# Causal convolution of a Mamba block moved from VectorE into TensorE's input projection

### Which function is being tuned?

```python
def _mamba(x, inW, cw, cb, xpW, dtW, dtb, Alog, Dp, outW):
    xz = x @ inW.T
    u, z = jnp.split(xz, 2, axis=-1)                 # 256 channels each
    uc = causal depthwise convolution of u with cw   # 4 taps per channel
    u = jax.nn.silu(uc + cb)
    xdbl = u @ xpW.T
    dtr, Bm, Cm = jnp.split(xdbl, [R, R + S], axis=-1)   # R = 8, S = 16
    dt = jax.nn.softplus(dtr @ dtW.T + dtb)
    A = -jnp.exp(Alog)
    # for every time: h = exp(dt * A) * h + (dt * u) * B ;  y = sum over S of h * C
    y = y + u * Dp
    y = y * jax.nn.silu(z)
    return y @ outW.T
```

### Which lines change?

The four taps are folded into the weights of the u projection: for each of the 8 parameter sets, w_taps[:, k, d] = in_W[:, d] * conv_w[d, k] is made once at the start and kept in DRAM, and the u projection becomes four matmuls that accumulate over shifted views of the padded normalised input. The 8 convolution operations a unit on VectorE go. The projection weights have one buffer instead of two. The sum matmuls of a state come one step after its product instead of two, and both stand between the first and the second piece of the step; the pieces of u are spread over steps 8, 10, 12 and 14, those of z come at 15 and 16, and the final norm is at step 23 where it was at step 11.

```diff
-        SUM_LAG = 2
+        SUM_LAG = 1
...
-        hnT = scratch([P, T])
-        u_pad = scratch([P, HALVES, T + 2 * PAD])
+        hn_pad = scratch([P, T + 2 * PAD])
+        hnT = hn_pad[:, PAD:PAD + T]
...
-        proj = hnT[0:XP, :]
+        proj = scratch([XP, T])
+        t_one = scratch([P, T])
+        t_rest = scratch([P, T])
...
-        w_in = scratch([P, 2, 2 * DIN])
-        w_xp = scratch([P, 2, HALVES, XP])
-        w_dt = scratch([RANK, 2, DIN])
-        w_out = scratch([P, 2, HALVES, C])
-        t_one = u_pad[:, 0, PAD:PAD + T]
-        t_rest = u_pad[:, 1, PAD:PAD + T]
+        w_taps = scratch([P, TAPS, DIN])
+        w_gate = scratch([P, DIN])
+        w_xp = scratch([P, HALVES, XP])
+        w_dt = scratch([RANK, DIN])
+        w_out = scratch([P, HALVES, C])
...
-        T_CONV = T_U + 1
-        T_Z = T_U + 3
-        T_FIN = T_Z - 1
-        T_SILU = T_CONV + HALVES * TAPS - 1
+        T_Z = T_U + 7
+        T_SILU = T_Z + 2
         T_XPROJ = T_SILU + 2
         T_DT = (T_XPROJ + 2, PER_UNIT)
         HEAD_UNIT = 5
+        T_FIN = T_DT[0] + 2
...
-                if t in (T_U, T_U + 1):
-                    found += [("u", n + 1, 2 * (t - T_U) + g) for g in range(2)]
+                if t in (T_U, T_U + 2, T_U + 4, T_U + 6):
+                    found.append(("u", n + 1, (t - T_U) // 2))
...
+        def mamba_weights_tensor(pe):
+            for n in range(UNITS):
+                if n >= 2:
+                    pe.wait_ge(taps_made, n - 1)
+                for k in range(TAPS):
+                    for h in range(HALVES):
+                        at = k * DIN + h * P
+                        last = nc.tensor.matmul(tap_bank(n)[:, at:at + P], col(n, CONV_W + h * TAPS + k).to_broadcast([P, P]), ident[:, :],
+                                                start=True, stop=True)
+                last.then_inc(taps_spread, 1)
...
+            for n in range(UNITS):
+                sp.dma_start(staged(n), a[tag + "_in_W"][layer][:, 0:DIN]).then_inc(taps_staged, 16)
+            for n in range(UNITS):
+                sp.wait_ge(taps_made, n + 1)
+                sp.dma_start(tap_rows[n], rw_k2[:, n % HC2, :]).then_inc(taps_stored[n % HC2], 16)
...
+            dve.wait_ge(taps_staged, 16 * UNITS)
+            for n in range(UNITS):
+                dve.wait_ge(taps_spread, n + 1)
+                if n >= HC2:
+                    dve.wait_ge(taps_stored[n % HC2], 16 * (n // HC2))
+                nc.vector.tensor_tensor(rw_k2[:, n % HC2, :].rearrange("p (k d) -> p k d", k=TAPS),
+                                        staged(n).unsqueeze(1).to_broadcast([P, TAPS, DIN]),
+                                        tap_bank(n).rearrange("p (k d) -> p k d", k=TAPS), ALU.mult).then_inc(taps_made, 1)
...
+            def tap_proj(n, k, taps):
+                h, g = divmod(k, 2)
+                if taps[0] == 0:
+                    pe.wait_ge(m_in_loaded, 32 * (n + 1))
+                    for c in range(2):
+                        pe.wait_ge(*read_mark("turn", n, c))
+                    piece("u", n, k)
+                for tap in taps:
+                    at = (tap if n % 2 == 0 else 2 * PAD - tap) + g * BANK
+                    last = nc.tensor.matmul(work("u", n, k), w_taps[:, tap, h * P:(h + 1) * P], hn_pad[:, at:at + BANK],
+                                            start=(tap == 0), stop=(tap == TAPS - 1))
+                if taps[-1] == TAPS - 1:
+                    last.then_inc(work_ready, 1)
...
-                if q >= SUM_LAG:
-                    sum_states(q - SUM_LAG, 0)
+                if pieces and pieces[0][0] == "u":
+                    tap_proj(n + 1, pieces[0][2], range(0, 2))
+                    for g in range(2):
+                        sum_states(q - SUM_LAG, g)
+                    tap_proj(n + 1, pieces[0][2], range(2, TAPS))
+                    continue
                 for p in pieces[0:1]:
                     make(*p)
                 if q >= SUM_LAG:
-                    sum_states(q - SUM_LAG, 1)
+                    for g in range(2):
+                        sum_states(q - SUM_LAG, g)
                 for p in pieces[1:]:
                     make(*p)
...
-                act.activation(u_pad[:, h, PAD + g * BANK:PAD + (g + 1) * BANK], work("u", n, k), ACT.Copy).then_inc(read_of("u", n, k), 1)
+                act.activation(u[:, 2 * (n % 2) + h, cols[g]], work("u", n, k), ACT.Copy).then_inc(read_of("u", n, k), 1)
...
-                    if t in (T_U, T_U + 1):
-                        for g in range(2):
-                            u_out(n + 1, 2 * (t - T_U) + g)
+                    if t in (T_U + 1, T_U + 3, T_U + 5, T_U + 7):
+                        u_out(n + 1, (t - T_U) // 2)
...
-            def convolve(n, h, k):
...
-                if k == 0:
-                    step = nc.vector.tensor_scalar(half, source, weight, None, ALU.mult)
-                else:
-                    step = nc.vector.scalar_tensor_tensor(half, source, weight, half, ALU.mult, ALU.add)
...
-                if more and T_CONV <= t < T_CONV + HALVES * TAPS:
-                    convolve(n + 1, *divmod(t - T_CONV, TAPS))
```

More of the change, by code:

```diff
@@ L948, in macaron_kernel @@
         skip_diag = scratch([P, 2, P])
-        w_in = scratch([P, 2, 2 * DIN])
-        w_xp = scratch([P, 2, HALVES, XP])
-        w_dt = scratch([RANK, 2, DIN])
-        w_out = scratch([P, 2, HALVES, C])
-        t_one = u_pad[:, 0, PAD:PAD + T]
-        t_rest = u_pad[:, 1, PAD:PAD + T]
+        w_taps = scratch([P, TAPS, DIN])
[3 more added lines that the diff above has]
+        w_out = scratch([P, HALVES, C])
+        unit_tag = [("L1_attn_" + ("fw", "bw")[n % 2], n // 2) for n in range(UNITS)]
         slot_bank = [psum[:, 0:T], psum[:, T:2 * T]]
         y_bank = psum[:, 2 * T:3 * T]
+        tap_rows = nc.dram_tensor("tap_rows", (UNITS, P, TAPS * DIN), F32, kind="Internal").ap()
         bc_rows = nc.dram_tensor("bc_rows", (2, 2 * STATE, T), F32, kind="Internal").ap()
@@ L964, in macaron_kernel @@
         m_begun = sem("m_begun")
-        m_weights = [sem("m_weights_fw"), sem("m_weights_bw")]
+        taps_staged = sem("taps_staged")
+        taps_spread = sem("taps_spread")
+        taps_made = sem("taps_made")
+        taps_stored = [sem(f"taps_stored{k}") for k in range(HC2)]
+        m_in_loaded = sem("m_in_loaded")
+        m_low_loaded = sem("m_low_loaded")
+        m_out_loaded = sem("m_out_loaded")
         m_chain = sem("m_chain")
@@ L974, in macaron_kernel @@
         work_read = [sem("work_read_even"), sem("work_read_odd")]
-        conv_ready = sem("conv_ready")
         u_ready = sem("u_ready")
@@ L1055, in pieces_at @@
             if other is not None and other[0] == "final":
-                if t == T_FIN + 3:
+                if t == T_FIN + 5:
                     found += [("final", other[1:], g) for g in range(2)]
-                if t == T_FIN + 4:
+                if t == T_FIN + 6:
                     found += [("merge", other[1:], g) for g in range(2)]
@@ L1092, in residual, with staged, tap_bank @@
             return res_in[:, :, :] if n % UNITS < 2 else res[:, n % 2, :, :]
+        def staged(n):
+            return (rw_mk, rw_mv)[n // 4][:, (n % 4) * DIN:(n % 4 + 1) * DIN]
+        def tap_bank(n):
+            return psum[:, (4 + 2 * (n % 2)) * BANK:(6 + 2 * (n % 2)) * BANK]
+        def mamba_weights_tensor(pe):
+            pe.wait_ge(ident_ready, 2)
+            pe.wait_ge(m_col_loaded, 64)
+            for n in range(UNITS):
[7 more added lines that the diff above has]
+                last.then_inc(taps_spread, 1)
         def mamba_weights_sync(sp):
@@ L1098, in mamba_weights_sync @@
             sp.dma_start(merge_b[:, :], a["L1_attn_merge_b"].rearrange("(o c) -> o c", o=1)).then_inc(m_col_loaded, 16)
+            for n in range(UNITS):
+                tag, layer = unit_tag[n]
+                sp.dma_start(staged(n), a[tag + "_in_W"][layer][:, 0:DIN]).then_inc(taps_staged, 16)
+            for n in range(UNITS):
+                sp.wait_ge(taps_made, n + 1)
+                sp.dma_start(tap_rows[n], rw_k2[:, n % HC2, :]).then_inc(taps_stored[n % HC2], 16)
         def mamba_weights_pool(pool):
@@ L1119, in mamba_sync, with load_in, load_low, load_out @@
         def mamba_sync(sp):
-            def load(n):
-                d, layer, tag = n % 2, n % UNITS // 2, "L1_attn_" + ("fw", "bw")[n % 2]
-                sp.dma_start(w_in[:, d, :], a[tag + "_in_W"][layer]).then_inc(m_weights[d], 16)
-                xp = a[tag + "_xproj_W"][layer].rearrange("(h p) r -> p h r", p=P)
[L1124 to L1127, removed]
+            def load_in(n):
+                tag, layer = unit_tag[n % UNITS]
+                if n > 0:
+                    sp.wait_ge(work_ready, place["z", n - 1, 3] + 1)
+                sp.dma_start(w_taps[:, :, :], tap_rows[n % UNITS].rearrange("p (k d) -> p k d", k=TAPS)).then_inc(m_in_loaded, 16)
```

(89 more changed lines are left out.)

### What does the profiler show before the change?

The page is one execution under the profiler, slowest core; times in us unless marked ns, Lnnn a source line. Parts: engine busy times, 40 slices in busy tenths (PEclk is TensorE's granted clock), DMA queues, the critical chain, the costliest instruction groups (busy, mean ns, idle before and its releaser), DMA issues.

```text
span 12509.7 us, 98440 instructions
## 1 busy us (share of the span) xinstructions
PE 9038.2 (72%) x27707; PEld 4462.4 (36%) x27707; DVE 10127.4 (81%) x11113; ACT 7579.7 (61%) x9119; POOL 6120.8 (49%) x2671
## 2 busy tenths in 40 slices
PE   4444599977777777777776777777677677777999
PEld 3322367742222223222222222222222222224776
DVE  7766832249999999999999999999999999995222
ACT  1222233357777777777777777777777777774333
POOL 0000000027667676676776767677676776763000
PEclk7666699988888888888888888888888888888999
DMA  1000000027777777777777777777777777773000
GB/s 33 0 0 0 0 0 0 0 93 256 250 247 254 252 249 250 253 250 248 256 252 249 251 254 250 250 255 251 248 253 250 250 253 253 251 250 133 0 0 13
DMA packets 679384, 2207.06 MB, mean 176 GB/s; under 512 B 105081, under 2 KB 140090, under 8 KB 679018
## 3 DMA queue, kind: packets, MB, share of 16 engines
q1 hardware_dynamic: 679018, 2203.03, 51.4%
HBM read 2190.16 MB, written 12.58 MB: 176 GB/s over the span
## 4 chain that ended last, share of the span: by engine, by line
DVE 61%; PE 24%; issue 11%; ACT 3%; DVEq 1%; SPq 0%; POOL 0%; DMA 0%; ACTq 0%; POOLq 0%
DVE arena L1616 25%; DVE psum L1606 17%; PE psum L840 8%; PE psum L830 7%; DVE arena L1583 4%; PE psum L1260 2%; DVE arena L1598 2%; DVE arena L1592 2%; PE psum L1203 2%; DVE stats L1556 1%; DVE arena L1524 1%; PE psum L1258 1%; DVE arena L1581 1%; DVEq L1615 1%; DVE arena L124 1%
## 5 line engine op out<-in xcount | busy, mean ns | idle before, releaser
L1468 POOL TENSOR_TENSOR arena<-arena 128x1024 f32<-128x1024 f32 x2048 | 5369.8, 2625 | 2551.5 <-DVE arena L1616 1556.0
L1260 PE MATMUL psum<-arena,ident 128*128 128x512 f32 x8192 | 4578.5, 682 | 1716.0 <-POOL arena L1468 1712.9
L1616 DVE TENSOR_TENSOR_SCAN arena<-arena,psum 128x1024 f32<-128x1024 f32 x2048 | 4681.1, 2286 | 258.6 <-DVE psum L1606 3.9
L1382 ACT ACTIVATE psum<-arena 128x1024 f32<-128x1024 f32 x2048 | 2098.4, 1025 | 2033.4 <-DVE arena L1616 2030.0
L1260 PEld LDWEIGHTS psum<-arena,ident 128*128 128x128 f32 x8192 | 1572.6, 210 | 4271.8 <-POOL arena L1468 2749.6
L1606 DVE TENSOR_TENSOR psum<-arena,psum 128x1024 f32<-128x1024 f32 x2048 | 2487.2, 1214 | 33.0 <-ACT psum L1382 30.5
L1375 ACT ACTIVATE arena<-arena,m_col 128x1024 f32<-128x1024 f32 x2048 | 2323.0, 1137 | 4.2 <-POOL arena L1494 1.9
L884 ACT ACTIVATE arena<-psum,b 128x512 f32<-128x512 f32 x1024 | 700.7, 687 | 1109.4 <-PE psum L830 1107.0
L1476 POOL TENSOR_TENSOR arena<-arena,minus_one 128x8 f32<-128x8 f32 x88 | 18.2, 207 | 2696.6 <-DVE arena L1565 2696.6
L792 DVE SCALAR_TENSOR_TENSOR arena<-psum,route,arena 128x128 f32<-128x128 f32 x1024 | 286.9, 344 | 1153.0 <-PE psum L840 1146.5
L840 PEld LDWEIGHTS psum<-arena 128*128 128x128 f32 x8192 | 985.6, 198 | 164.0 <-issue 105.1
(11 more groups left out here) (194 smaller groups left out, 8572.9 us busy)
## 6 DMA issues: line engine op xcount, KB each, us to landing
arena<-bc_rows SPq DMA_DIRECT2D x4096, 512.0 KB, 4.6
arena<-in_L_attn_fw_in_W_dram SPq DMA_DIRECT2D x32, 256.0 KB
arena<-in_L_attn_bw_in_W_dram SPq DMA_DIRECT2D x32, 256.0 KB
bc_rows<-arena SPq DMA_DIRECT2D x64, 128.0 KB, 1.9
x<-in_L_attn_x_dram SPq DMA_DIRECT2D x8, 512.0 KB, 7.2
arena<-in_L_ffn_w_dram SPq DMA_DIRECT2D x2, 2048.0 KB, 8.9
arena<-in_L_attn_fw_out_W_dram SPq DMA_DIRECT2D x32, 128.0 KB
arena<-in_L_attn_bw_out_W_dram SPq DMA_DIRECT2D x32, 128.0 KB
```

Source lines behind the costliest of these rows:

```text
L1260: last = nc.tensor.matmul(y_bank[:, cols[g]], ident[:, :], prod[:, q % BUFS, cols[g]], start=False, stop=(s == STATE - 1))
L1382: act.activation(slot_bank[q % 2], b_all[:, q % B_BUFS, :], ACT.Copy).then_inc(b_copied, 1)
L1468: pool.tensor_tensor(prod[:, q % BUFS, :], state[:, q % BUFS, :], c_all[:, q % C_BUFS, :], ALU.mult).then_inc(multiplied, 1)
L1616: nc.vector.tensor_tensor_scan(state[:, q % BUFS, along], decay[:, along], driven[:, along], 0.0, ALU.mult, ALU.add).then_inc(scanned, 1)
```

### How long did it take before?

| what | value |
|---|---|
| time, median of 3 | 12506.06 us |
| profiled execution: its own time, its span | 12511.41 us, 12509.7 us |
| VectorE, TensorE, ScalarE, GpSimd busy, share of the span | 81%, 72%, 61%, 49% |
| VectorE of 128.0 us in the scan stage (from 3500 us and from 3628 us) | 123.52 us and 124.20 us busy |
| TensorE in the same two stretches | 92.05 us and 95.37 us busy, granted clock 0.85 and 0.84 |
| ScalarE and GpSimd in the same two stretches | 91.57 and 95.04 us; 90.12 and 90.02 us busy |
| share of 16 DMA engines there | 0.72 and 0.71, 251 and 246 GB/s |
| u and z projection matmul, 512 columns (L1197) | 594 ns mean |
| decay on ScalarE (L1375) | 1137 ns mean |
| norm applied by ScalarE (L1360), a 128x128 tile, eight to a norm | 481 ns mean |
| matmul of the first 110 us (L383), 128 columns | 390 ns mean |
| VectorE waiting in 3500 to 4012 us, by the view of waits | 0.9 us in 2 waits of L1606, ended by ScalarE's L1382 |

### Faster or slower?

Run time went down by 2.7%.

| | before | after |
|---|---|---|
| time, median | 12505.11 us (12504.07 to 12510.01, 4 runs) | 12161.58 us (12160.01 to 12162.64, 4 runs) |
| ratio after / before | | 0.9725, 95% interval 0.9712 to 0.9738 |
| profiled execution, span | 12509.7 us | 12160.6 us |
| first to last drive product of the scan stage | 2712.46 to 11407.89: 8695.4 us | 2736.47 to 11056.97: 8320.5 us |

The kernel is 343.5 us faster. By the traces the scan stage starts 24.0 us later and is 374.9 us shorter. The parts behind it did not change: from the last product to the end of the span it is 1101.8 us before and 1103.6 us after. The profiled execution of the kernel before was some 6 us longer than its median, so the two spans differ by 349.1 us and the medians by 343.5 us.

What follows compares the result with a forecast made beforehand. The prediction took VectorE as the limit in the scan stage. From 12506 us it took 542 for the taps and added 22 for the start and 100 for stalls: 12086 us, range 11970 to 12190 us.

Steps and rivals of the forecast that it cites:

- The taps: Scan stage, VectorE: removing six fused taps (1.19 us each) and two first taps (0.67 us) per unit saves 542 us.
- TensorE has room: Scan stage: twelve extra TensorE matmuls a unit, about 0.6 us each, fit, with TensorE some 85% busy.
- The start: Kernel start: VectorE waits for 64 spread matmuls and makes eight products, partly overlapped, costing an estimated 22 us.
- The stalls: Scan stage: VectorE stalls 50 us around z and Silu, and 50 us in some 24 units with the other norm moved.
- The mechanism that the prediction feared: Scan stage: second z and turn pieces, behind both sum matmuls, come some 4 us after the scan; ScalarE waits for them.

### Why was the prediction right in its direction and 75.6 us too low?

The main cause of the measured gain is the work taken off VectorE. Four kernels form a square. With the old order of pieces, the kernel took 12505 us with the convolution and 12131 us without it. With all the rest of the change in place, it took 12703 us with operations of the same size put back on VectorE and 12162 us without them. So VectorE's load is worth 542 us in the new order and 374 us in the old. All the rest of the change cost 198 us beside that load, and 30 us (12161.6 against 12131.2 us, most of it the 24 to 28 us by which the scan stage starts later) once the load was gone. The kernels of 12131 and 12703 us were run once each.

**The taps, forecast 542 us.** The prediction read the price of a tap from the distance of two products, 1.19 us for a fused tap and 0.67 us for a first one, 8.5 us a unit. This was right: putting such operations back into the new kernel cost 541.8 us, and VectorE's waits in the scan loop came out even there (248 us without them, 251 us with them), so that the difference is the work itself.

**TensorE has room, forecast 0 us.** The prediction had the twelve further matmuls of a unit as free, at about 0.6 us each, since TensorE would be some 85% busy. It was 80% busy, and they were not free: with one tap matmul in place of four the kernel was 75.6 us faster. By the profiled executions, 81.7 us apart as the runs with one tap spread over 12 us, 11.0 us lie ahead of the scan loop and 70.4 us in it. The price was misread as well. A matmul of 512 columns is two rows of the trace, so the mean of a row, 0.59 us, is not that of a matmul: the twelve kept TensorE busy for 10.6 us a unit, not 7. In the same way the sums of a step, taken as 1.37 us, are four rows, which take 1.88 us in the kernel before:

```profile
3677.62 1.88 PE L1260 MATMUL psum<-arena,ident 128*128 128x512 f32 x4
```

A mean busy share does not say whether a piece is ready when the next engine asks for it. With four tap matmuls around the sums up to step 14, the second z piece at step 16 came late: a wait of 46 us in all, which vanished with one tap. The update of the residual at step 3 waited 48 us for the output projection, and 25 us with one tap.

**The start, forecast 22 us.** Measured 18.0 us to the first norm of the program, of which 15.0 us were left when the Mamba stage began. TensorE set the pace of the weights, with eight matmuls to a parameter set and 1.79 us from product to product (54.65 to 56.44 us). The term was about right. That the first drive product came 24.0 us later is another sum: 9.0 us more went into the preparation of the first unit, which the prediction had not counted, and which took 10 us less with one tap matmul in place of four.

**The stalls, forecast 100 us.** This is the term that missed most, by its size and its places. The prediction had 50 us around z and Silu and 50 us where the other norm moved. VectorE's waits in the scan loop rose from 37 to 248 us, by 211 us.

- Around z, Silu and x: 46 us after step 16 and 86 us after step 20, less the 28 us that stood at steps 22 and 23 before, so 104 us instead of 50.
- At steps 28 to 31, where the other norm now is: 27.8 us, in the 22 units that have one, instead of 50.
- Not foreseen: 48 us after step 3 and 28.5 us after step 7. With the sums of a state one step behind its product instead of two, the gate is at step 1 and the output projection at steps 2 and 3; with the sums put back to two steps behind, the wait of the residual update fell from 50 to 7 us over the whole run and the one after step 7 went. Other waits for ScalarE grew there.

The mechanism that the prediction feared was real: with both pieces of a step ahead of the sums the kernel took 84.8 us less, and 46 us after step 16, 16 us after step 20, 12 us at steps 28 to 31 and 7 us after step 3 of the waits went. The rest of the wait after step 20 has two parts. Leaving out the two Silu of z cut it from 86 to 29 us, so ScalarE's own work is one. With VectorE's old load put back it did not go but grew to 157 us, and ScalarE waited 228.3 us in all for TensorE's x projection, against 70.8 us. So that wait is not a matter of short steps on VectorE alone; that the x projection is what makes it is argued from these waits, and no run took it away.

**What was left out of the sum.** The lost-part operation of softplus at step 4 went from 2.57 to 1.20 us, a gain of 88 us. It came with the shorter lag of the sums, not with the taps. Without the convolution in the old order it stayed at 2.67 us, and with the old load put back in the new order it stayed at 1.20 us; in the new kernel with the sums two steps behind, VectorE's busy time for it rose from 153.7 to 221.7 us, so 68 of the 88 us came back. The Trainium skill, GPSIMD Engine Reference, section Specifications, says that VectorE's instructions with two SBUF inputs contend with GpSimd for shared SBUF interfaces; the trace agrees, as this operation reads two SBUF tiles and took 2.99 us when GpSimd's product had started 0.45 us ahead of it, and 1.20 us when VectorE was first. The multiplication of dt and u took the other way, from a mean of 1.85 to 2.02 us, 22 us over its 128 operations.

**The sum.** Over the scan loop: the taps in 63 units at 8.48 us, 534 us, and the 88 us make 622 us; the further waits, 211 us, and the 22 us take 233 us back. That leaves 389 us, where 374.9 us were measured; 14 us are not assigned. The prediction's 12086 us missed by 75.6 us (that the taps left out gave the same figure is chance) because it set 100 us against what came to 233 us, and did not have the 88 us on the other side. That the miss is not larger is luck: the 88 us hid part of it. What these two leave of the 75.6 us, some 30 us, is the 14 us not assigned, the taps of the first unit ahead of the loop (8 us), some 4 us at the start and the end, and the 6 us by which the profiled execution before lay above the median.

What stays open is which single chain makes the old order, too, give back about 160 us when the taps go: its waits sit at steps 15 to 17 and 21 to 23, and no run changed the old order there.

### What carries over to other kernels?

When work leaves the engine that is the limit, its price is read well from the distance between two of its regular instructions, but the gain is that less what the next engines, in program order, can no longer hide; here work worth 542 us was taken off, and the old schedule kept only 374 us of it. Look at each place where one engine waits in the same step for another's piece, and put the piece ahead of the bulk work, not behind it: making both small pieces of a step ahead of TensorE's sums was worth 84.8 us. A busy share of 80% says nothing of that; take part of the new work out in a trial (three of four tap matmuls less gave 75.6 us), and look at what each step of the loop waits for. Before a row's mean is taken as the price of an operation, count how many rows one operation makes: here it was two.

### What did the runs show of the hardware?

Which of two engines starts first decides who pays. In one pair of rows, VectorE's operation on two SBUF tiles took 1.20 us when it started 0.22 us ahead of GpSimd's product, which then took 3.21 us instead of 2.37 us; it took 2.99 us when it started 0.45 us behind, and GpSimd's product then kept its 2.37 us. All such pairs of the two timelines fall the same way. In the 191 where VectorE's operation started first (64 before, 127 after) it took 1.20 us and GpSimd's product 2.91 to 3.21 us. In the 63 where GpSimd's product started first, by 0.32 to 1.44 us (all before), the product took 2.35 to 2.37 us and VectorE's operation 2.01 to 3.13 us: it ended 1.07 to 1.10 us after the product, as if it had run only then. A shift by under a microsecond between the two, brought about by the lag of TensorE's sums, moved 88 us.

TensorE's granted clock did not fall with more matmuls: between 3500 and 6500 us it was 0.86 to 0.87 before and 0.90 to 0.91 after, with TensorE busy 71 to 72% of the time before and 80% after. It is not the tap matmuls that raised it: with one tap matmul in place of four it was 0.91 to 0.92, with TensorE 73 to 74% busy. The first of the windows of the kernel after (us, busy and count of PE, PEld, DVE, ACT, POOL, then the clock, the DMA share and GB/s):

```profile
3500.00:4500.00 1000.00, 803.20 (x1860) 328.58 (x1860) 937.73 (x718) 762.58 (x862) 699.67 (x317) 0.91 0.79 265
```
